# A five-stage transformer kernel: x's tiles sent between weight tiles, the last down tile's banks reversed, and parts of the first attention reordered

**Profile.** The page is one execution under the profiler, slowest core; times in us unless marked ns, Lnnn a source line. Parts: engine busy times, 40 slices in busy tenths (PEclk is TensorE's granted clock), DMA queues, the critical chain, the costliest instruction groups (busy, mean ns, idle before and its releaser), DMA issues.

```text
span 2322.0 us, 35837 instructions
## 1 busy us (share of the span) xinstructions
PE 2233.3 (96%) x13843; PEld 1854.5 (80%) x13843; DVE 1024.4 (44%) x2542; ACT 721.1 (31%) x1560; POOL 767.7 (33%) x670
## 2 busy tenths in 40 slices
PE   6999999899999899999999999989999998999999
PEld 5888887787888688888888888878777786888887
DVE  2333243566656623323332232368777775232221
ACT  1112111344545312211111111146666663112111
POOL 5500042233444770001720001447666667600000
PEclk9999999899999999999999999999999999999999
DMA  5200012322000130000310000200000002200000
GB/s 157 79 0 0 0 48 80 119 95 62 1 0 1 51 97 1 1 0 23 95 34 1 0 0 14 59 1 2 2 3 2 2 2 62 77 19 19 0 18 19
DMA packets 40085, 72.22 MB, mean 31 GB/s; under 512 B 5360, under 2 KB 7152, under 8 KB 39952
## 3 DMA queue, kind: packets, MB, share of 16 engines
q1 hardware_dynamic: 38368, 67.24, 9.9%
q10 hardware_dynamic: 1584, 3.15, 0.4%
HBM read 57.72 MB, written 12.65 MB: 30 GB/s over the span
## 4 chain that ended last, share of the span: by engine, by line
PE 85%; DVE 7%; issue 3%; ACT 2%; POOL 2%; DMA 0%; SPq 0%; DVEq 0%; POOLq 0%; ACTq 0%
PE ps L227 41%; PE ps L244 20%; PE ps L697 7%; PE ps L1308 4%; PE ps L1346 3%; PE ps L1331 2%; PE ps L1317 2%; PE ps L1362 2%; PE ps L212 1%; DVE sb_a_p L1566 1%; PE ps L1379 1%; PE ps L775 1%; DVE sb_a_sums L1018 1%; POOL sb_a_p L623 1%; PE ps L803 1%
## 5 line engine op out<-in xcount | busy, mean ns | idle before, releaser
L227 PE MATMUL ps<-sb_ffn_xT_hi,sb_ffn_gate_hi 128*128 128x512 f32 (+1 forms) x704 | 275.7, 392 | 2.8 <-DVE sb_ffn_xT_lo L348 2.8
L244 PE MATMUL ps<-sb_ffn_down_hi,sb_ffn_hT_hi 128*128 128x512 f32 (+1 forms) x704 | 276.4, 393 | 0.0
L227 PE MATMUL ps<-sb_ffn_xT_hi,sb_ffn_gate_lo 128*128 128x512 f32 (+1 forms) x704 | 275.3, 391 | 0.0
L227 PE MATMUL ps<-sb_ffn_xT_lo,sb_ffn_gate_hi 128*128 128x512 f32 (+1 forms) x704 | 275.1, 391 | 0.0
L227 PE MATMUL ps<-sb_ffn_xT_lo,sb_ffn_up_hi 128*128 128x512 f32 (+1 forms) x704 | 274.4, 390 | 0.0
L227 PE MATMUL ps<-sb_ffn_xT_hi,sb_ffn_up_hi 128*128 128x512 f32 (+1 forms) x704 | 274.2, 390 | 0.0
L227 PE MATMUL ps<-sb_ffn_xT_hi,sb_ffn_up_lo 128*128 128x512 f32 (+1 forms) x704 | 274.2, 390 | 0.0
L244 PE MATMUL ps<-sb_ffn_down_hi,sb_ffn_hT_lo 128*128 128x512 f32 (+1 forms) x704 | 274.2, 389 | 0.0
L244 PE MATMUL ps<-sb_ffn_down_lo,sb_ffn_hT_hi 128*128 128x512 f32 (+1 forms) x704 | 274.1, 389 | 0.0
L302 ACT ACTIVATE sb_ffn_hT_hi<-sb_ffn_act 128x512 fp32r<-128x512 f32 (+1 forms) x176 | 111.2, 632 | 523.8 <-DVE sb_ffn_act L361 523.8
L361 DVE SCALAR_TENSOR_TENSOR sb_ffn_act<-ps,sb_ffn_act 128x512 f32<-128x512 f32 (+1 forms) x88 | 60.8, 691 | 431.1 <-PE ps L227 431.1
(11 more groups left out here) (178 smaller groups left out, 4533.2 us busy)
## 6 DMA issues: line engine op xcount, KB each, us to landing
sb_ffn_stage<-in_L_gate SPq DMA_DIRECT2D x20, 256.0 KB, 2.7
sb_ffn_stage<-in_L_up SPq DMA_DIRECT2D x20, 256.0 KB, 2.7
sb_ffn_stage<-in_L_down SPq DMA_DIRECT2D x20, 256.0 KB, 2.6
sb_ffn_stage<-merged_gate SPq DMA_DIRECT2D x20, 256.0 KB, 2.7
sb_ffn_stage<-merged_up SPq DMA_DIRECT2D x20, 256.0 KB, 2.7
sb_ffn_stage<-merged_down SPq DMA_DIRECT2D x20, 256.0 KB, 2.6
sb_a_stage<-in_a_w SPq DMA_DIRECT2D x18, 256.0 KB, 2.7
out<-sb_x SPq DMA_DIRECT2D x4, 1024.0 KB, 4.2
```

The lines of the kernel that those rows point to most:

```text
L227: last = pe.matmul(ps[0:width(m), 2 * (m % 2) + i, :], w[a][:, c:c + width(m)], M.xT[b][:, k, :], start=(k == 0 and q == 0), stop=(k == KD ...
L244: last = pe.matmul(ps[:, 4 + t, :], M.hT[a][0:width(m), m % HR, t * P:(t + 1) * P], M.down[b][0:width(m), m, :], start=(m == 0 and q == 0) ...
```

**Starting point.**

| what | value |
|---|---|
| time, median of three (lowest, highest) | 2322.44 us (2320.49, 2323.71) |
| the profiled execution: its own time, span | 2323.77 us, 2322.0 us |
| TensorE busy (share of the span) | 2233.3 us (96%) |
| VectorE, ScalarE, GpSimd busy | 1024.4, 721.1, 767.7 us |
| mean granted TensorE clock | 0.991 of full speed |
| weight tile of 256 KB, issue to landing | 2.7 us |
| store of x, 1024 KB, issue to landing | 4.2 us |
| first weight tile split by GpSimd, high part begins; next tile's begins | 15.48 us; 17.47 us |

**Reference program.**

```python
x = x + 0.5 * L0_ffn(layernorm(x))    # silu(gate * ag) * (up * au), then down * ad; hidden width 1376
x = x + L0_attn(layernorm(x))         # conv of 3 taps to q, k, v; 16 heads of 64, causal in blocks of 128; wo; proj
x = x + 0.5 * L0_ffn(layernorm(x))
x = x + 0.5 * L1_ffn(layernorm(x))    # weights plus low-rank products b @ a (rank 16)
x = x + L1_attn(layernorm(x))         # 32 heads of 16, causal over 64 tokens
x = x + 0.5 * L1_ffn(layernorm(x))
```

**Modification.** The first group's x arrives as four loads of one tile on SyncE, and the other twelve tiles follow one by one between weight tiles. The identity, the scales and the other constants move to ScalarE's queue, and each engine waits only for those it needs. A new opening computes statistics tile by tile, normalises into four buffers and turns them, after twelve rounds of transposes of the identity on TensorE. GpSimd waits for the four normalised tiles before it splits the first weight. When an attention follows, the last hidden tile's down products and residuals go from bank 7 to bank 4, and `a0` begins its convolution after the first of these residuals. In `a0` the statistics for the next stage move to the sequence with index 6, one value tile moves behind a convolution (on ScalarE too), one token rest moves before the masking, and the merges change places, banks and waits. The last group is stored tile by tile.

```diff
--- before.py
+++ after.py
...
@@ -130,16 +130,15 @@
     return M
 
 
-def ffn_scales(sp, s, M, A):
+def ffn_scales(act, s, M, A):
 
     full = NM - 1
     for dst, n in ((M.ag, "ag"), (M.au, "au")):
-        sp.dma_start(dst[:, 0:full], A[n]).then_inc(s.scale_in, 16)
-        sp.dma_start(dst[0:width(full), full:NM], A[f"{n}_tail"]).then_inc(s.scale_in, 16)
-    sp.dma_start(M.ad[:, :], A["ad"].partition_broadcast(P)).then_inc(s.scale_in, 16)
-
-
-def ffn_load(sp, s, M, A, first, layers):
+        act.dma_start(dst[:, 0:full], A[n]).then_inc(s.scale_in, 16)
+        act.dma_start(dst[0:width(full), full:NM], A[f"{n}_tail"]).then_inc(s.scale_in, 16)
+
+
+def ffn_load(sp, s, M, A, first, layers, x_tile):
 
     u = first * NM * 3
...
@@ -153,6 +152,8 @@
                     src = (w.gate if kind == "gate" else w.up)[:, m * D:m * D + KD * width(m)]
                     dst = M.stage[:, u % 2, 0:KD * width(m)]
                 sp.dma_start(dst, src).then_inc(s.stage_in[u % 2], 16)
+                if 3 <= u < 3 + NT - GT:
+                    x_tile(u - 3 + GT)
                 u += 1
 
...
@@ -192,6 +193,7 @@
     for n in range(first, first + len(layers)):
         if n == first and not opened:
             rstd(n * NG)
+            pool.wait_ge(s.xn, GT)
         for m in range(NM):
             split(n, m)
...
@@ -202,6 +204,41 @@
             rstd(n * NG + 1)
         for g in range(2, NG):
             rstd(n * NG + g)
+
+
+def ffn_opening_xn(M, t):
+
+    return (M.xn if t < 2 else M.act)[:, t % 2, :]
+
+
+def ffn_opening_tensor(pe, s, M, C, ps):
+
+    for t in range(12):
+        for k in range(KD):
+            pe.transpose(ps[:, 4, k * P:(k + 1) * P], C.ident[:, :], C.ident[:, :])
+    for half in range(2):
+        pe.wait_ge(s.xn, 2 * half + 2)
+        for t in (2 * half, 2 * half + 1):
+            for k in range(KD):
+                last = pe.transpose(ps[:, t, k * P:(k + 1) * P], ffn_opening_xn(M, t)[:, k * P:(k + 1) * P], C.ident[:, :])
+        last.then_inc(s.t_done, 1)
+
+
+def ffn_opening_vector(dve, s, M, X, x_tile_in, ps):
+
+    for t in range(GT):
+        dve.wait_ge(x_tile_in[t], 16)
+        last = dve.bn_stats(M.bn[:, t, :], X(0, t))
+    last.then_inc(s.bn, 1)
+    dve.wait_ge(s.bn, 1)
+    ffn_aggregate(dve, s, M)
+    dve.wait_ge(s.rstd, 1)
+    for t in range(GT):
+        dve.scalar_tensor_tensor(out=ffn_opening_xn(M, t), in0=X(0, t), scalar=M.mv[:, t, 0:1],
+                                 in1=M.rstd[:, t:t + 1].to_broadcast([P, D]), op0=ALU.subtract, op1=ALU.mult)\
+            .then_inc(s.xn, 1)
+    ffn_token_rests(dve, s, M, ps, 0, 0, 0)
+    ffn_token_rests(dve, s, M, ps, 0, 1, 2)
 
 
...
@@ -229,25 +266,30 @@
         last.then_inc(done, 1)
 
 
+def acc_order(m, final):
+
+    return range(GT - 1, -1, -1) if final and m == NM - 1 else range(GT)
+
...
@@ -264,11 +306,10 @@
         if more:
             pe.wait_ge(s.h, NM * g + NM)
             ffn_transposes(pe, s, M, C, ps, g + 1, 1, 0)
-        down(g, n, NM - 1)
+        down(g, n, NM - 1, final=bool(tokens and not more))
 
     if not opened:
-        ffn_transposes(pe, s, M, C, ps, first * NG, 0, 0)
-        ffn_transposes(pe, s, M, C, ps, first * NG, 1, 2)
+        ffn_opening_tensor(pe, s, M, C, ps)
     for n in range(first, first + len(layers)):
         more = n + 1 < first + len(layers)
...
@@ -364,15 +405,15 @@
     dve.tensor_tensor(M.hT[1][0:r, m % HR, :], a, f32(M.hT[0][0:r, m % HR, :]), ALU.subtract).then_inc(s.h_lo, 1)
 
 
-def ffn_vector(dve, s, M, X, x_in, ps, first, layers, opened, tokens):
-
-    def residual(g, xg, w):
-        for t in range(GT):
-            dve.wait_ge(s.acc_done, GT * g + t + 1)
+def ffn_vector(dve, s, M, X, x_tile_in, x_in, ps, first, layers, opened, tokens):
+
+    def residual(g, xg, w, final):
+        for n, t in enumerate(acc_order(NM - 1, final)):
+            dve.wait_ge(s.acc_done, GT * g + n + 1)
             out = ps[:, 4 + t, :]
             if w.scaled:
                 dve.tensor_tensor(out, out, M.ad[:, :], ALU.mult).then_inc(s.acc_scaled, 1)
-                dve.wait_ge(s.acc_scaled, GT * g + t + 1)
+                dve.wait_ge(s.acc_scaled, GT * g + n + 1)
                 dve.tensor_tensor(X(xg, t), out, X(xg, t), ALU.add).then_inc(s.acc_free, 1)
             else:
...
@@ -396,22 +437,17 @@
                 ffn_normalise(dve, s, M, X, g + 1, next_xg, 0)
             if tokens and next_xg is None:
                 tokens(m)
-        residual(g, xg, w)
+        residual(g, xg, w, bool(tokens and next_xg is None))
         if tokens and next_xg is None:
             tokens(NM)
 
     if not opened:
-        dve.wait_ge(s.scale_in, 80)
+        ffn_opening_vector(dve, s, M, X, x_tile_in, ps)
+        dve.wait_ge(s.scale_in, 64)
+        dve.wait_ge(s.ad_in, 16)
         dve.tensor_scalar(M.ad[:, :], M.ad[:, :], 0.5, None, ALU.mult).then_inc(s.ad_halved, 1)
         dve.wait_ge(s.ad_halved, 1)
         dve.sem_inc(s.acc_free, GT)
-        ffn_statistics(dve, s, M, X, 0)
-        dve.wait_ge(s.bn, 1)
-        ffn_aggregate(dve, s, M)
-        ffn_normalise(dve, s, M, X, 0, 0, 0)
-        ffn_normalise(dve, s, M, X, 0, 0, 1)
-        ffn_token_rests(dve, s, M, ps, 0, 0, 0)
-        ffn_token_rests(dve, s, M, ps, 0, 1, 2)
     for n, w in enumerate(layers, first):
         if opened and n == first:
...
@@ -629,7 +665,7 @@
         n, u = unit_of(i, c + 2)
         if exists(n):
             shift(n, u)
-        if isinstance(i, int) and i == NSEQ - 1 and c == 1:
+        if isinstance(i, int) and (i, c) == (NSEQ - 2, 3):
             rstd()
         if c == 0 and exists(i):
...
@@ -648,9 +684,9 @@
         last.then_inc(s.t_done, 1)
 
 
-MERGES = {(-1, 0): (0, 0, 2), (-1, 1): (2, 0, 2), (-1, 2): (1, 0, 2), (-1, 3): (1, 0, 2), (0, 0): (1, 1, 2),
-          (0, 1): (1, 0, 2), (0, 2): (0, 0, 1), (0, 3): (1, 0, 1), (1, 0): (1, 0, 1), (1, 1): (1, 0, 1),
-          (1, 2): (0, 0, 1), (1, 3): (1, 0, 1), (2, 0): (1, 0, 1), (2, 1): (1, 0, 1)}
+MERGES = {(-1, 0): (0, 0, 2), (-1, 1): (2, 2, 2), (-1, 2): (0, 0, 2), (-1, 3): (1, 0, 2), (0, 0): (2, 2, 2),
+          (0, 1): (2, 0, 1), (0, 2): (1, 0, 0), (0, 3): (1, 0, 0), (1, 0): (1, 0, 1), (1, 1): (1, 0, 1),
+          (1, 2): (1, 0, 0), (1, 3): (1, 0, 0), (2, 0): (1, 0, 1), (2, 1): (1, 0, 0)}
 
 
...
@@ -661,7 +697,7 @@
     return range(first, first + MERGES[i, c][place])
 
 
-FACTORS_AT = {(-1, 0, 0): range(0, 6), (-1, 0, 1): range(6, 8), (-1, 1, 1): range(8, 12)}
+FACTORS_AT = {(-1, 0, 0): range(0, 8), (-1, 0, 1): range(8, 12)}
 
 
 def factors_at(i, c, place):
@@ -671,22 +707,16 @@
 
 def merge_bank(u):
 
-    two = sum(sum(n) for at, n in MERGES.items() if at <= (0, 0))
-    one = sum(sum(n) for at, n in MERGES.items() if at <= (0, 1))
-    return (4 if u % 2 else 6) if u < two else 6 if u < one else 7
-
-
-def attn0_tensor(pe, s, M, C, ps, merge, transposes, gate_up):
+    early = sum(sum(n) for at, n in MERGES.items() if at <= (0, 1))
+    return (4 if u % 2 else 6) if u < early - 1 else 6 if u < early else 4
+
+
+def attn0_tensor(pe, s, M, C, ps, over, merge, transposes, gate_up):
 
     def merges(i, c, place):
         for u in merges_at(i, c, place):
-            if merge_bank(u) == 7 and place == 2:
-                if c == 2:
-                    pe.wait_ge(*((s.res, QT * i) if i else (s.xT_lo, QT * 2 + 1)))
-                elif c == 3:
-                    pe.wait_ge(s.xT_lo, QT * (i + 3))
-                else:
-                    pe.wait_ge(s.conv_lo, 3 * (i + 1) + c + 2)
+            if (i, c) > (0, 1):
+                pe.wait_ge(s.o_lo, C_UNITS * i + c - int(place == 0))
             merge.product(u, merge_bank(u))
 
...
@@ -855,15 +879,19 @@
             tokens(i + 2, 1)
         if c == 0 and exists(i + 1):
             convolve(i + 1, 0)
+            if first_tokens(i + 1):
+                over()
         merges(i, c, 1)
         n, u = unit_of(i, c - 1)
         if exists(n):
             weigh(n, u)
         n = i + c // 2
-        if exists(n):
+        if exists(n) and c:
             values(n, int(c < 2), c % 2)
         if c < 2 and exists(i + 1):
             convolve(i + 1, c + 1)
+        if exists(n) and c == 0:
+            values(n, 1, 0)
         if c == 2 and exists(i - 1):
             project(i - 1, 1)
...
@@ -1054,11 +1084,11 @@
         n, u = unit_of(i, c + 1)
         if exists(n):
             reciprocals(n, u)
-        n, u = unit_of(i, c + 2)
-        if exists(n):
-            masked(n, u)
         if c == 2 and exists(i + 2) and not first_tokens(i + 2):
             token_rests(i + 2, 0)
+        n, u = unit_of(i, c + 2)
+        if exists(n):
+            masked(n, u)
         if c == 3 and exists(i + 2) and not first_tokens(i + 2):
             token_rests(i + 2, 1)
         if exists(n):
@@ -1083,9 +1113,9 @@
             biased_rest(M.att[1][:, :], ps[:, 6, 0:SEQ], M.att[0][:, :], BO_AT).then_inc(s.att_lo, 1)
         for m in merges_at(i, c, 2):
             merge(m, merge_bank(m))
```

(94 more changed lines are left out.)

**Effect.** The edit saved 1.1% of the run time.

The changed kernel takes 2295.99 us (2293.86 to 2296.86) against 2321.47 us (2316.86 to 2323.71) for the kernel before, four executions each: 25.5 us less between the medians. The ratio is 0.9894, 95% interval 0.9881 to 0.9906: 1.06% faster.

A forecast was written before the change was run, and what follows sets the result against it. The prediction took TensorE to bound the kernel. Gains of 8 us (opening), 6 us (attention start), 4, 2 and 1 us (inside it) and 1.5 us (end) sum to 22.5 us; less 2.5 us for overlap: 2302.4 us, range 2293 to 2312 us.

The forecast's parts named there:

- Opening: Up to and through the first products: they start at about 15 us instead of 25.31 us; net gain 8 us.
- The clock term: First 72 products, slow at first: with TensorE already kept busy by filler transposes, most of 3.2 us should go.
- 5 us of new weight waits: Charge against the first products' gain: GpSimd's splits and weight loads through two buffers, x's tiles between, cost 5 us.
- Start of the first attention: Bank 7 finished first, its residual ends under the remaining down products: 6 us go.
- 2.5 us of slow products: The 36 products after the wait for the last residual take 7.05 us instead of 4.53 us; expected to go.
- Inside the attention: First attention: new merge places, earlier token rest and earlier statistics give 4, 2 and 1 us.
- 4 us for merges: First attention: new merge places recover 4 us of the 5.0 us of waits for merged slots at one line.
- 2 us for the token rest: First attention: the earlier token rest recovers 2 us of 4.3 us of TensorE's waits.
- 1 us for the statistics: First attention: computing the next stage's statistics earlier gives 1 us.
- End: Last store: 256 KB should land in about 2.7 us, where 1 MB takes 4.2 us; gain 1.5 us.
- the 2.5 us taken off for overlap: Whole kernel: deduction of 2.5 us from the 22.5 us sum of gains, for overlap between the terms.

**Why the prediction came out right in total, and where its terms missed.**

The forecast was 2302.4 us, 20 us below the 2322.44 us then known; measured were 2295.99 us, 25.5 us below the kernel before in the same comparison. The main cause: in the first attention TensorE, which bounds the kernel, waits less for token rests and merges, and that stage became 19.6 us shorter (396.26 to 376.69 us). The two profiled executions lie 29.9 us apart. Of that, besides the attention, the opening and the first feed-forward stage gave 8.1 us (its last product starts at 385.97 instead of 394.07 us), and the end 2.1 us. In the attention 12.7 us are idle time of TensorE; the other 6.9 us are the same products at a mean granted clock of 0.97 instead of 0.96, of which the forecast held only 2.5 us, at the stage's start.

Undoing single parts shows what carries it. With VectorE's wait for the scale `ad` back ahead of the opening's statistics, the first stage ended 8.0 us later. The attention took 10.1 us more with the merges in their old places, 8.4 us more with the token rest behind the masking, and its last stretch 4.3 us more with the next stage's statistics in the last sequence. These three add to 22.8 us, more than the 19.6 us of the whole: they overlap, or hold what single executions of one code differ by. For the token rest 5.6 us lie in the very steps that were changed; for the statistics 2.6 us remain against a run at a like clock.

- **Opening, forecast 8 us (products 10 us earlier, 3.2 us of clock, less 5 us of weight waits): measured 8.1 us, partly by luck.** The products came 8.85 us earlier, the clock's 3.2 us did not come, and the stage grew by only 0.75 us: two misses cancelled. VectorE's last statistics end at 7.2 instead of 13.6 us, 6.4 us of the 8.85 us; with the wait for `ad` ahead of them again the stage's last product returned to 394.01 us, so this wait was the cause. The other 2.4 us are a shorter chain from the statistics to the first product. In it, two normalisations had taken 2.24 us while GpSimd was splitting a weight tile, and the next two 1.00 us while it was idle; now all four take 2.76 us, and GpSimd begins to split after them. The Trainium skill, "SBUF — State Buffer", section "SBUF: two separate sides", says that VectorE, in a two-port mode or with two inputs in SBUF, and GpSimd share a port pair as an exclusive lock, so that whichever comes second blocks; the two durations agree, though no run here isolated it.
- **The clock term, 3.2 us back thanks to filler transposes on TensorE ahead of the first products: a step that failed.** The changed kernel's first products start 0.43 us apart (17.48, 17.91, 18.34 us) at a granted clock of 0.51, the 1.2 GHz level, although 48 filler transposes and the 16 transposes of x's tiles had run; TensorE had then waited 2.6 us for token rests. The Trainium skill, "TensorE: Matmul & The Clock Gate", section "Back-to-back issue gap", gives the start-to-start gap of single products of N columns as N/1.2 ns cold and N/2.4 + 2.5 ns warm, by estimate 427 and 216 ns for 512 columns; the trace agrees at 0.43 us and is slightly longer at 0.23 us. Nor did the clock matter: without the filler the stage's last product starts at 386.25 us. In another execution of the same opening the clock stayed at 1.00 and the first 24 products started about 0.23 us apart, but the 25th then waited 2.24 us for weights, and the stage's last product started at 386.08 us.
- **"5 us of new weight waits": right that weights limit, wrong as a cost beside the clock term.** The visible waits were 1.5 us. Weight loads and splits set the start of the 49th product at 31.0 to 31.3 us whether the products before it ran fast or slow, so the two terms were one. That GpSimd's first split, held until 11.95 us for the normalised tiles, sets this moment is likely but not shown: no run moved that wait alone.
- **Start of the first attention, 6 us: the step that failed most.** It took a wait of 3.5 us for the last residual and 2.5 us of slow products as pure loss, to go once the residuals run from bank 7 to bank 4. With the banks in rising order again the attention took 375.41 us, against 376.69 us changed, and TensorE idled 1.1 us more. The reversed order lets the first convolution go early, but the second needs the low part of the first one's output from VectorE. VectorE still has residuals (to 389.8 us), statistics (2.49 us) and the wait for GpSimd's rstd ahead of it: 3.5 us of waiting became 4.3 us. The slow products moved as well: the second convolution took 6.04 us instead of 4.50 us.
- **Inside the attention, 4 us for merges, 2 us for the token rest and 1 us for the statistics: right mechanisms, too small.** With the token rest back behind the masking, TensorE's waits for token rests return, 4.3 us in all, of which the forecast had taken 2 us. Each of five sequences becomes 1.0 to 1.2 us longer, more than the 0.8 to 0.9 us that TensorE visibly waits. The old merge places cost 10.1 us, 5.6 us of it in the two sequences in which the runs with the new places agree within 0.2 us (but for the one with the token rest): besides the waits for merged slots that the forecast read at one line, 5.0 us, merges waited for residuals and token rests of the bank they shared. The next statistics in the last sequence delay the softmax there and the normalisation behind rstd.
- **End, 1.5 us: right in kind, a little small.** The last store of 256 KB leaves 3.6 us from the last product's start to the end, instead of 5.7 us with 1 MB.

So the 6 us that hardly came and the 2.5 us taken off for overlap were covered by terms inside the attention that were about one and a half to four times too small, and by products that ran at a higher clock. The total was nearer than its parts, and that was luck.

**What to carry to other kernels.**

A wait that goes is worth only what the next wait on the same path leaves: before pricing it, look what the releasing engine still has in its queue, as VectorE's statistics and the wait for rstd here. In a software pipeline, count how often a short wait repeats and what the engine's in-order queue puts ahead of the instruction awaited; swapping two VectorE instructions was worth 1.0 to 1.2 us in each of five sequences. Where loads limit a stretch, neither a higher clock nor a start half a microsecond earlier shows in its end. And before a difference between two single executions is put down to an edit, look whether it lies in the steps that the edit touches, and what clock was granted there.

**What was not expected of the hardware.**

The second attention has the same code in all runs, yet took 417.5 to 423.7 us between the neighbouring feed-forward products. Its windows, with the rising banks and with the old merge places (window, length, TensorE busy and instructions, granted clock, DMA share, GB/s):

```profile
1497.60:1915.10 417.50, 390.71 (x4210) 1.00 0.01 3
```

```profile
1508.60:1932.20 423.60, 397.75 (x4210) 0.98 0.01 3
```

The same 4210 instructions kept TensorE busy 7.0 us longer at a mean granted clock of 0.98. Single executions therefore differ by up to 6 us in a stage that nothing touched. The first attention is not free of this either: its granted clock was 0.96 to 0.98 over the runs, and TensorE's busy time in it 351.7 to 359.5 us with the change or most of it. So the parts of this change are best judged by the steps they touch, and not by the whole time, or even a whole stage, of one run.
